# Narrow attention: one reciprocal for each sum, repeated and spread by TensorE, with a fourth early unit of keys and values and a new order of the narrow slots

## The chip, the cores and the metric

The kernel runs on the 8 NeuronCores of one Trainium2 chip. Each core computes 8 of the 64 sequences (512 tokens); the cores do not talk to each other. The metric is the device time in microseconds of the slowest core; the median of three runs before is 415.8 us (415.76 to 416.28).

## What is computed

Tokens x and a context, both 64 sequences of 64 tokens by 256 features, go through a stack of layers, each of which adds to x:

```
L0: x += tanh(gate) * attention(x, layernorm(ctx))            16 heads of 16, no bias
L1: x += attention(layernorm(x), ctx) + bias                  16 heads of 16, with biases
    x += MLP(layernorm(x))                                    256 -> 1024 -> 256, tanh gelu
L2: x += channel attention(norm(x), norm(ctx))                softmax over the 256 features
L3: x += attention(layernorm(x), ctx with one learned key)    16 heads of 128, twice
    x += MLP(layernorm(x))                                    256 -> 1024 -> 256, erf gelu
attention: softmax(q k^T / sqrt(head size)) v, per head, then the output projection
```

L0 and L1 are the two narrow attentions (heads of 16 features), L3's are the wide ones (heads of 128). The mask input is added to the narrow scores.

## The kernel before

All of it is one function, `cross_attention_stack`, written engine by engine: TensorE, ScalarE, VectorE, GpSimd and SyncE (which starts every transfer) each have their own program, in which they wait on semaphores. Each engine works through its own program in the order in which it is written. Products of precision are made from a high and a low part (`split_products`, L178): three products of fp32r operands for each. Weights come in blocks of 128x1024 (`chain`) and 128x1536 (`kv`), are split by ScalarE (high part, L1032 and L1038) and by VectorE or GpSimd (low part, L1345 and L1781), and stand in two raw and four split slots (`chain`), or one and two (`kv`, L417 and the following).

**Slots.** The narrow stage runs over 22 slots; layer g starts at slot `NARROW_START[g]` (0 and 11). In slot b after its start a layer has VectorE add the mask and find the maxima of sequence b (L1450, L1454), in the same slot GpSimd subtracts them (L1803), in the next ScalarE exponentiates (L1117), and in the one after TensorE transposes the scores (`narrow_turn`, L624) and ScalarE copies them back (L1123). Each second slot from 4 on, `narrow_attend` (L628) makes one tile of 128 tokens (two sequences).

**The sums.** `narrow_attend` multiplies the unnormalised probabilities of a tile twice: with `v_block` (16 matmuls of 64 columns, giving the heads, features in the partitions) and with `ones_pair`, a block of ones (16 more), which gives the sum of each head's row in all 16 of its partitions. Each fp32 matmul is two records in the trace, so each half shows as x32 on L646. `narrow_head_normal` (L1456) takes on VectorE the reciprocal of the whole 128x256 of sums (L1461) and multiplies the heads by it (L1463). From `heads` ScalarE and VectorE make the parts `headT_hi` (L1132, L1134) and `headT_lo` (L1471, L1474), and `narrow_project` makes the output. A bank of the two `head_banks` is used again two tiles later.

**Early keys and values.** The keys and values of the wide attentions depend on the context alone, so TensorE makes them ahead, in pieces (`key_or_value`, L522). A unit is two heads and has four pieces: two of keys (6 matmuls, read by ScalarE, L1049) and two of values (12 matmuls, read by VectorE, L1359). `place_pieces` names by hand the slot of each piece, `place_splits` those of the weight splits, and `FILL`, `SPLIT` and `LOW` hold them (L102 to L149). SyncE goes through the same places in order (L450) and issues the next load where a low part is placed. All pieces share one bank, so each waits for the read of the one before it (L531). Six units fit in the stores: the first `EARLY_UNITS` (3) beside the narrow layers' buffers, the others in memory that is theirs until L1 has ended, for which GpSimd waits (L1790). Before, the narrow slots hold pieces 0 to 11, the MLP piece 12, the channel stage pieces 13 to 19.

**Swapped values.** The values of the odd heads have to change the half of the partitions: ScalarE copies them to `v_here` (L1106), SyncE sends each half across into `v_there` (`swap_values`, L426), and VectorE places them in `v_block` (L1439).

`PE bank L495` is `accumulate`, through which all split products go, so its rows are told apart by their operands: `cT, kv` are pieces, `headT` the output, `xT` and `c0T` queries, keys and values.

## Time and profile before

| | |
|---|---|
| Median of three runs | 415.8 us |
| The profiled execution's own time | 416.86 us |
| Span of its slowest core (core 2), first to last instruction | 415.1 us |
| Spans of the eight cores | 411.2 to 415.1 us |
| TensorE, VectorE, ScalarE, GpSimd busy | 371.8, 258.6, 229.1, 136.7 us |
| TensorE matmuls and loads | 4270 records each |

The stages of the slowest core, by the times of their instructions: load and first norms to 24 us, narrow attentions to 108.5, first MLP to 137, channel attention to 172, wide attentions to 391, second MLP to 415. In the rows below a time is microseconds from the span's start, PE is TensorE's matmuls and PEld its weight loads, DVE is VectorE, ACT ScalarE, POOL GpSimd and SPq the queue of SyncE. "x32" is the number of instructions in a row, and what stands in brackets behind `<-` is what ended an engine's idle time.

### The profile page before, as it was taken

To read this page: it belongs to the slowest core of one execution; us is meant where nothing else is said; L and a number is where in the kernel's file an instruction comes from. 1 tells how busy PE (TensorE), PEld (TensorE's weight loads), DVE (VectorE), ACT (ScalarE), POOL (GpSimd) and SP (SyncE) were. 2 spreads that over 40 slices of the span, in tenths; PEclk is the share of its full clock that TensorE was granted. 3 is DMA by queue.
4 is the path that set the end of the run, shared out by engine and by line. 5 is a ranking of instruction groups with operands and counts; after the bars stand their busy time and mean duration, and the time that the engine had idled before them with its cause. 6 is when DMAs were issued, how large, how long until landed. Compare 5 with 4: busy or idle time off the path is not lost.

```text
span 415.1 us, 10447 instructions; the slowest of 8 cores (411.2 to 415.1 us)
## 1 busy us (share of the span) xinstructions
PE 371.8 (90%) x4270; PEld 323.3 (78%) x4270; DVE 258.6 (62%) x529; ACT 229.1 (55%) x432; POOL 136.7 (33%) x185
## 2 busy tenths in 40 slices
PE   6787878768999888889999999999899999999897
PEld 5775766658899655668988989898579898789797
DVE  6869697797957566646544456437475456664742
ACT  2596733645687465657274374645464554734662
POOL 2384241743041401427442351435173301210300
PEclk9889998998999999999999999999999999999999
DMA  8746131121113310413321303312231011111001
GB/s 199 211 122 217 54 108 45 28 77 52 53 51 114 99 44 0 150 53 130 128 78 52 128 2 134 122 53 77 77 105 52 2 52 52 53 54 52 0 2 51
DMA packets 9999, 32.51 MB, mean 78 GB/s; under 512 B 1440, under 2 KB 3168, under 8 KB 9952
## 3 DMA queue, kind: packets, MB, share of 16 engines
q1 hardware_dynamic: 9952, 31.85, 24.2%
q8 instruction: 34, 0.56, 0.6%
q14 instruction: 13, 0.11, 0.1%
HBM read 30.27 MB, written 0.52 MB: 74 GB/s over the span
## 4 chain that ended last, share of the span: by engine, by line
PE 60%; DVE 18%; issue 8%; ACT 7%; POOL 3%; DMA 2%; SPq 0%; POOLq 0%; ACTq 0%; DVEq 0%
PE bank L495 32%; PE bank L915 8%; PE bank L741 6%; PE bank L868 4%; PE bank L895 3%; DVE inv_heads L1461 2%; DVE x_norm L1388 2%; DMA columns<-in_columns 2%; PE bank L881 1%; POOL rstd L1758 1%; DVE stats L1373 1%; ACT spare_heads L1259 1%; POOL probs L1803 1%; PE bank L798 1%; ACT chain_hi L1032 1%
## 5 line engine op out<-in xcount | busy, mean ns | idle before, releaser
L1825 POOL TENSOR_TENSOR probs_wide<-exp_wide,inv_sum 128x256 f32<-128x256 f32 x32 | 20.6, 645 | 93.3 <-DVE inv_sum L1634 93.3
L1345 DVE TENSOR_TENSOR chain_lo<-chain_raw,chain_hi 128x1024 fp32r<-128x1024 f32 x28 | 36.8, 1316 | 14.3 <-ACT chain_hi L1032 14.2
L1781 POOL TENSOR_TENSOR kv_lo<-kv_raw,kv_hi 128x256 fp32r<-128x256 f32 x44 | 35.5, 838 | 28.5 <-ACT kv_hi L1038 28.5
L495 PE MATMUL bank<-xT_hi,chain_hi 128*128 128x256 f32 (+1 forms) x148 | 39.8, 351 | 3.0 <-ACT q_wide L1237 2.5
L495 PE MATMUL bank<-xT_lo,chain_hi 128*128 128x256 f32 (+1 forms) x148 | 37.1, 333 | 1.1 <-DVE xT_lo L1402 0.9
L495 PE MATMUL bank<-xT_hi,chain_lo 128*128 128x256 f32 (+1 forms) x148 | 36.6, 329 | 0.0
L1622 DVE TENSOR_REDUCE row_max<-bank 128x4 f32<-128x260 f32 x32 | 13.3, 414 | 37.4 <-PE bank L868 37.4
L1237 ACT ACTIVATE q_wide<-bank,columns 128x512 f32<-128x512 f32 x32 | 22.0, 687 | 25.5 <-PE bank L495 24.0
L1758 POOL TENSOR_TENSOR rstd<-rstd,minus_half 128x2 f32<-128x2 f32 x14 | 10.2, 728 | 74.4 <-DVE rstd L1381 74.4
L495 PE MATMUL bank<-kv_hi,cT_hi 128*128 128x256 f32 x128 | 27.3, 295 | 7.1 <-DVE late_store L1359 2.9
L1032 ACT ACTIVATE chain_hi<-chain_raw 128x1024 fp32r<-128x1024 f32 x28 | 29.4, 1049 | 6.9 <-DMA chain_raw<-in_chain 6.4
L1243 ACT ACTIVATE exp_wide<-exp_wide 128x260 f32<-128x260 f32 x32 | 13.5, 421 | 32.0 <-DVE exp_wide L1625 31.7
L495 PEld LDWEIGHTS bank<-xT_hi,chain_hi 128*128 128x128 f32 x148 | 23.6, 193 | 6.6 <-issue 5.3
L495 PEld LDWEIGHTS bank<-xT_lo,chain_hi 128*128 128x128 f32 x148 | 25.0, 191 | 4.6 <-DVE xT_lo L1402 1.9
L1803 POOL TENSOR_TENSOR probs<-probs,row_max 128x512 f32<-128x512 f32 x16 | 18.3, 1148 | 31.0 <-DVE row_max L1454 30.9
L495 PEld LDWEIGHTS bank<-kv_hi,cT_hi 128*128 128x128 f32 x128 | 20.0, 189 | 10.2 <-DVE late_store L1359 3.8
L495 PEld LDWEIGHTS bank<-xT_hi,chain_lo 128*128 128x128 f32 x148 | 25.2, 191 | 2.6
L495 PE MATMUL bank<-kv_hi,cT_lo 128*128 128x256 f32 x128 | 25.7, 282 | 0.0
L495 PE MATMUL bank<-kv_lo,cT_hi 128*128 128x256 f32 x128 | 25.7, 282 | 0.0
L1641 DVE SCALAR_TENSOR_TENSOR head_lo<-bank,columns,head_hi 128x256 fp32r<-128x256 f32 x52 | 21.6, 477 | 6.2 <-ACT head_hi L1259 5.6
L495 PE MATMUL bank<-cT_hi,kv_hi 128*128 128x512 f32 x64 | 21.5, 417 | 1.6 <-DVE early_store L1359 1.6
L1049 ACT ACTIVATE early_store<-bank,columns 128x512 f32<-128x512 f32 x18 | 12.3, 685 | 18.0 <-PE bank L495 18.0
(192 smaller groups left out, 1013.7 us busy)
## 6 DMA issues: line engine op xcount, KB each, us to landing
chain_raw<-in_chain SPq DMA_DIRECT2D x28, 512.0 KB, 3.8
kv_raw<-in_kv SPq DMA_DIRECT2D x11, 768.0 KB, 4.4
contexts<-in_kv SPq DMA_DIRECT2D x5, 768.0 KB, 4.4
v_there<-v_here SPq DMA_DIRECT2D x8, 128.0 KB, 3.0
rows<-in_rows SPq DMA_DIRECT2D x1, 640.0 KB, 8.1
contexts<-in_ctx SPq DMA_DIRECT2D x2, 256.0 KB, 2.9
x_norm<-in_xT SPq DMA_DIRECT2D x1, 512.0 KB, 8.3
early_store<-in_ctxT SPq DMA_DIRECT2D x1, 512.0 KB, 10.6
```

The source lines that it names most:

```text
L495: mm = pe.matmul(to, stationary(left, k), moving(right, k), start=(n == 0 and k == 0), stop=(n == len(parts) - 1 and k == depth - 1))
L741: mm = pe.matmul(bank[:, first:first + D], left[:, at % HIDDEN_DEPTH, i * HALF + t * P:i * HALF + (t + 1) * P], right[:, (2 * j + i) % 4, ...
L868: mm = pe.matmul(score_banks[0][HALVES[t % 2], at:at + KEYS], q_wide[:, h % 2, t * P + j * SEQ:t * P + (j + 1) * SEQ], key_store(u)[:, h % ...
L915: mm = pe.matmul(wide_out_banks[s][:, u * D:(u + 1) * D], left[:, t * P:(t + 1) * P], right[:, h % 4, :], start=(h == 0 and u == 0 and k = ...
L1032: nc.scalar.activation(chain_hi[:, b % CHAIN_SLOTS, :], chain_raw[:, b % CHAIN_RAW, :], ACT.Identity).then_inc(chain_high, 1)
L1237: nc.scalar.activation(q_wide[:, h % 2, :], front[0][:, :], ACT.Identity, bias=col(f"bq_w{i}", h)).then_inc(front_read[0], 1)
L1345: nc.vector.tensor_tensor(chain_lo[:, at, :], chain_raw[:, b % CHAIN_RAW, :], chain_hi[:, at, :].bitcast(F32), ALU.subtract).then_inc(chai ...
L1641: last = nc.vector.scalar_tensor_tensor(out=of_sequence(low, j), in0=bank.rearrange("p (t n) -> p t n", n=SEQ), scalar=col(f"bias_v_w{i}", ...
L1758: nc.gpsimd.tensor_tensor(rstd[:, part], rstd[:, part], minus_half[:, 0:1].broadcast_to([P, HALF_TILES]), ALU.pow).then_inc(rstd_done, 1)
L1781: last = nc.gpsimd.tensor_tensor(kv_lo[:, at, part], raw_of(u)[:, part], kv_hi[:, at, part].bitcast(F32), ALU.subtract)
L1803: nc.gpsimd.tensor_tensor(probs[:, at, :, :], probs[:, at, :, :], top, ALU.subtract).then_inc(shifted, 1)
L1825: nc.gpsimd.tensor_tensor(probs_wide[:, h % 2, :, :], exp_wide[:, h % 2, :, 0:SEQ], inv, ALU.mult).then_inc(w_normed, 1)
```

## The change

It has three parts, made together.

*The sums.* They are now computed with the probabilities as the stationary operand and `own_half` (128x2, which keys belong to which of the two heads) as the moving one: 32 matmuls of 2 columns a tile, which give 16 sums for each of 128 tokens, tokens in the partitions. ScalarE copies the unnormalised heads out of the bank (`narrow_head_copy`). VectorE inverts 128x16 and repeats each value 16 times (`narrow_head_invert`), TensorE transposes the 128x256 back into the bank with two transposes (`narrow_spread`), and VectorE multiplies in place (`narrow_head_normal`). `own_half` is made by a reduction of the identity on VectorE; the three memsets of `ones_pair` on GpSimd go.

*A fourth early unit.* `EARLY_UNITS` is 4. To make room `v_there` is halved, so a swap waits for the placing of the one before it, and `c0T_hi` shares its memory with later buffers.

*A new order.* 15 pieces stand in the narrow slots, one in the MLP, four in the channel stage; the splits are placed anew. In slots 11 and 21 of TensorE `narrow_spread` of a layer's last tile stands behind the slot's pieces; VectorE inverts it in slots 10 and 21 and multiplies at the start of slot 11 and, in slot 21, behind `turned_low`.

In the diff a line with an engine's name only says where the following lines stand.

```diff
-EARLY_UNITS = 3
+EARLY_UNITS = 4
...
-place_pieces(0, "narrow", [6, 8, 9, 10, 11, 12, 13, 16, 18, 19, 20, 21])
-place_pieces(12, "mlp0", [9])
-place_pieces(13, "channel", [1, 1, 2, 3, 5, 6, 7])
+place_pieces(0, "narrow", [4, 4, 7, 9, 10, 11, 12, 13, 13, 16, 17, 18, 19, 20, 21])
+place_pieces(15, "mlp0", [1])
+place_pieces(16, "channel", [1, 3, 5, 8])
+place_splits("kv", 0, "narrow", [1, 5, 9, 18], [1, 5, 9, 19])
+place_splits("kv", 4, "mlp0", [3], [4])
+place_splits("kv", 5, "channel", [5], [9])
+place_splits("chain", 2, "narrow", [1, 2, 7, 11, 16], [3, 4, 7, 20, 21])
+place_splits("chain", 7, "mlp0", [0, 6, 7], [1, 7, 7])
+place_splits("chain", 10, "channel", [8], [9])
-place_splits("kv", 0, "narrow", [1, 8, 13])
-place_splits("kv", 3, "mlp0", [3, 9])
-place_splits("kv", 5, "channel", [8])
-place_splits("chain", 2, "narrow", [2, 4, 7, 13, 20], [4, 5, 9, 18, 21])
-place_splits("chain", 7, "mlp0", [2, 6, 6])
-place_splits("chain", 10, "channel", [9])
...
-        ones_pair = sbuf("ones_pair", [P, PAIR_COLUMNS])
+        own_half, inv_spread = sbuf("own_half", [P, 2]), sbuf("inv_spread", [P, HEADS, NHD])
-        inv_sum, inv_heads = sbuf("inv_sum", [P, NARROW_DEPTH, QH * 2]), sbuf("inv_heads", [P, HALF])
+        inv_sum, inv_heads = sbuf("inv_sum", [P, NARROW_DEPTH, QH * 2]), sbuf("inv_heads", [P, HEADS])
...
 SyncE, swap_values(g, f)
                 sp.wait_ge(v_copied, 2 * g + f + 1)
-                if g:
-                    sp.wait_ge(v_placed, f + 1)
+                wait_count(sp, v_placed, 2 * g + f)
                 for s in range(2):
-                    sp.dma_start(v_there[HALVES[s], tiles], v_here[HALVES[1 - s], tiles]).then_inc(v_swapped[f], 16)
+                    sp.dma_start(v_there[HALVES[s]], v_here[HALVES[1 - s], tiles]).then_inc(v_swapped[f], 16)
...
 TensorE, narrow_attend(g, t)
-                for total in range(2):
-                    for half in range(2):
...
+                for half in range(2):
+                    for m in range(KT):
+                        first = m * P + half * SEQ
+                        for j in range(QH):
+                            pe.matmul(head_banks[tile % 2][j * PAIR_COLUMNS:(j + 1) * PAIR_COLUMNS, first:first + SEQ],
+                                      v_block[:, 2 * t + half, m * QH + j, :],
+                                      probsT[:, (2 * t + j // 2) % NARROW_DEPTH, m * 2 + j % 2, half * SEQ:(half + 1) * SEQ],
+                                      start=True, stop=True)
+                for m in range(KT):
+                    for j in range(QH):
+                        first = HALF + m * 2 * QH + 2 * j
+                        for rows in range(0, P, PAIR_COLUMNS):
+                            mm = pe.matmul(head_banks[tile % 2][rows:rows + PAIR_COLUMNS, first:first + 2],
+                                           probsT[:, (2 * t + j // 2) % NARROW_DEPTH, m * 2 + j % 2, rows:rows + PAIR_COLUMNS],
+                                           own_half[:, :], start=True, stop=True)
                 mm.then_inc(attended, 1)
+
+            def narrow_spread(g, t):
+
+                tile = TILES * g + t
+                pe.wait_ge(head_repeated, tile + 1)
+                for m in range(KT):
+                    mm = pe.transpose(head_banks[tile % 2][:, HALF + m * P:HALF + (m + 1) * P],
+                                      inv_spread[:, m * 2 * QH:(m + 1) * 2 * QH, :].rearrange("p h n -> p (h n)"), ident[:, :])
+                mm.then_inc(head_spread, 1)
...
 TensorE, narrow(), for each layer g
                         if slot - start in range(4, UNITS + 4, 2):
                             narrow_attend(g, (slot - start - 4) // 2)
+                        if slot - start in (5, 7, 9):
+                            narrow_spread(g, (slot - start - 5) // 2)
                         if 0 <= slot - start - 2 < UNITS:
                             narrow_turn(g, slot - start - 2)
...
 ScalarE, in slots start + 4, + 6, + 8 ahead of narrow_read_turned, and at the end of slots 10 and 21
+            def narrow_head_copy(g, t):
+                tile = TILES * g + t
+                act.wait_ge(attended, tile + 1)
+                if g:
+                    act.wait_ge(heads_low, t // HALF_TILES + 1)
+                nc.scalar.activation(heads[:, :, t * P:(t + 1) * P],
+                                     head_banks[tile % 2][:, 0:HALF].rearrange("p (m n) -> p m n", m=KT),
+                                     ACT.Identity).then_inc(head_copied, 1)
...
 VectorE, narrow_head_invert ahead of narrow_find_max of slots start + 5, + 7, + 9, narrow_head_normal behind it
+            def narrow_head_invert(g, t):
+
+                tile = TILES * g + t
+                dve.wait_ge(head_copied, tile + 1)
+                nc.vector.reciprocal(inv_heads[:, :], head_banks[tile % 2][:, HALF:HALF + HEADS]).then_inc(head_inverted, 1)
+                dve.wait_ge(head_inverted, tile + 1)
+                nc.vector.tensor_copy(inv_spread[:, :, :], inv_heads[:, :].rearrange("p (h a) -> p h a", a=1).broadcast_to(
+                    [P, HEADS, NHD])).then_inc(head_repeated, 1)
+
             def narrow_head_normal(g, t):
 
                 tile, bank = TILES * g + t, head_banks[(TILES * g + t) % 2]
-                dve.wait_ge(attended, tile + 1)
-                wait_count(dve, head_normal, tile)
-                nc.vector.reciprocal(inv_heads[:, :], bank[:, HALF:]).then_inc(head_inverted, 1)
-                dve.wait_ge(head_inverted, tile + 1)
-                nc.vector.tensor_tensor(heads[:, :, t * P:(t + 1) * P], bank[:, 0:HALF].rearrange("p (m n) -> p m n", m=KT),
-                                        inv_heads[:, :].rearrange("p (m n) -> p m n", m=KT), ALU.mult).then_inc(head_normal, 1)
+                dve.wait_ge(head_spread, tile + 1)
+                nc.vector.tensor_tensor(heads[:, :, t * P:(t + 1) * P], heads[:, :, t * P:(t + 1) * P],
+                                        bank[:, HALF:].rearrange("p (m n) -> p m n", m=KT), ALU.mult).then_inc(head_normal, 1)
...
 VectorE, ahead of narrow()
+            dve.wait_ge(ident_ready, 2)
+            nc.vector.tensor_reduce(own_half[:, :], ident[:, :].rearrange("p (b n) -> p b n", n=SEQ), AX.X,
+                                    ALU.add).then_inc(halves_marked, 1)
...
 GpSimd, ahead of narrow()
-            pool.wait_ge(given_low, 4)
-            nc.gpsimd.memset(ones_pair[:, :], 0.0).then_inc(ones_set, 1)
-            for j, part in enumerate(HALVES):
-                pool.wait_ge(ones_set, 1 + j)
-                nc.gpsimd.memset(ones_pair[part, j * NHD:(j + 1) * NHD], 1.0).then_inc(ones_set, 1)
-            pool.wait_ge(ones_set, 3)
```

## Rows read from the trace of the kernel before

**Rows 1.** The page: span, and busy time (share) and instructions by engine.

```profile
span 415.1 us, 10447 instructions; the slowest of 8 cores (411.2 to 415.1 us)
...
PE 371.8 (90%) x4270; PEld 323.3 (78%) x4270; DVE 258.6 (62%) x529; ACT 229.1 (55%) x432; POOL 136.7 (33%) x185
```

**Rows 2.** Stretches: length, busy PE, PEld, DVE, ACT, POOL; granted clock, DMA share, GB/s.

```profile
24.00:108.50 84.50, 66.12 (x933) 54.36 (x929) 67.58 (x109) 48.30 (x89) 35.50 (x41) 0.94 0.26 81
108.50:137.00 28.50, 28.50 (x219) 26.37 (x220) 18.89 (x36) 20.68 (x37) 6.79 (x9) 1.00 0.31 98
137.00:172.00 35.00, 28.85 (x186) 21.16 (x185) 23.74 (x64) 20.10 (x52) 10.43 (x15) 1.00 0.08 28
```

**Rows 3.** Waits of TensorE, 24 to 108.5 us: in all, times, longest.

```profile
PE bank L624 <- ACT probs L1117: 4.3, 3, 1.8
PE bank L646 <- ACT probsT L1123: 3.9, 3, 3.0
```

**Rows 4.** Chain of waits, 24 to 109 us: start, us, engine and line.

```profile
35.31 1.68 DVE inv_heads L1461
...
83.18 1.43 PE bank L495 x12
...
89.77 1.77 DVE inv_heads L1461
...
104.33 1.76 DVE inv_heads L1461
```

**Rows 5.** Order of time, 86 to 109 us: start, us, instruction, idle before.

```profile
93.46 0.65 PE L646 MATMUL bank<-probsT,v_block 128*32 128x64 f32 x32 [2.98 <-ACT probsT L1123]
```

**Rows 6.** Order of time, 18.5 to 30 us.

```profile
23.66 0.12 POOL L1869 MEMSET ones_pair<- 128x32 f32 x1
...
23.84 0.27 POOL L1872 MEMSET ones_pair<- 64x16 f32 x2
24.17 0.69 DVE L1450 SCALAR_TENSOR_TENSOR probs<-bank,mask_bias 128x512 f32<-128x512 f32 x1 [0.50 <-PE bank L615]
```

**Rows 7.** Groups of VectorE, 24 to 108.5 us: busy, mean ns, idle before.

```profile
L1461 DVE RECIPROCAL inv_heads<-bank 128x256 f32<-128x256 f32 x8 | 14.0, 1748 | 0.0
...
L1454 DVE TENSOR_REDUCE row_max<-probs 128x8 f32<-128x512 f32 x14 | 9.6, 686 | 0.5
...
L1463 DVE TENSOR_TENSOR heads<-bank,inv_heads 128x256 f32<-128x256 f32 x8 | 3.4, 424 | 0.3
```

**Rows 8.** A group of VectorE, 137 to 172 us.

```profile
L1581 DVE RECIPROCAL inv_sum<-row_sum 128x2 f32<-128x2 f32 x8 | 1.2, 154 | 0.0
```

**Rows 9.** A group of ScalarE, 137 to 172 us.

```profile
L1206 ACT ACTIVATE channel_probs<-bank,row_max 128x256 f32<-128x256 f32 x16 | 7.5, 472 | 13.1 <-DVE row_max L1575 13.1
```

**Rows 10.** Order of time, 62 to 87 us.

```profile
81.49 0.65 PE L646 MATMUL bank<-probsT,v_block 128*32 128x64 f32 x32
...
81.96 0.63 PE L646 MATMUL bank<-probsT,ones_pair 128*32 128x64 f32 x32
...
82.52 0.66 PE L624 MATMUL bank<-ident,probs 128*128 128x128 f32 x4
...
82.93 0.48 PE L495 MATMUL bank<-kv_hi,cT_hi 128*128 128x256 f32 x2
```

**Rows 11.** Chain of waits, 133 to 176 us.

```profile
135.96 1.60 PE bank L495 x6
...
156.74 1.69 PE bank L495 x12
```

**Rows 12.** Waits of TensorE, 137 to 172 us.

```profile
PE bank L495 <- ACT late_store L1049: 1.5, 2, 0.8
PE bank L495 <- DVE late_store L1359: 1.4, 2, 0.9
```

**Rows 13.** Order of time, 30 to 62 us.

```profile
30.87 1.11 SPq L433 DMA_DIRECT2D v_there<-v_here  x2
...
38.83 1.36 DVE L1439 COPY v_block<-v_there 64x256 f32<-64x256 f32 x2
```

More of the change, by code:

```diff
@@ L639, in narrow_attend @@
                 wait_count(pe, head_normal, tile - 1)
-                for total in range(2):
-                    for half in range(2):
-                        for m in range(KT):
-                            first = total * HALF + m * P + half * SEQ
-                            for j in range(QH):
-                                pair = m * QH + j
-                                mm = pe.matmul(head_banks[tile % 2][j * PAIR_COLUMNS:(j + 1) * PAIR_COLUMNS, first:first + SEQ],
-                                               ones_pair[:, :] if total else v_block[:, 2 * t + half, pair, :],
-                                               probsT[:, (2 * t + j // 2) % NARROW_DEPTH, m * 2 + j % 2, half * SEQ:(half + 1) * SEQ],
-                                               start=True, stop=True)
@@ L662, in narrow @@
                         fill("narrow", slot)
+                        narrow_spread(0, 3)
                     elif slot == 14:
@@ L707, in narrow @@
                         fill("narrow", slot)
+                        narrow_spread(1, 3)
             def expand(n, step):
@@ L1147, in narrow @@
                             narrow_heads_high(g, 0)
+                        if slot - start in (4, 6, 8):
+                            narrow_head_copy(g, (slot - start - 4) // 2)
                         if 0 <= slot - start - 2 < UNITS:
```

32 lines of the change are left out of this document (19 added, 13 removed).

## The prediction

> **What bounds the kernel now.** I read the page first: TensorE is busy 90% of the 415.1 us span, the next engine, VectorE, 62% [rows 1]. What can be won lies where TensorE idles, so the second view is the busy time by stretch [rows 2]. The narrow attention (24 to 108.5 us) holds 66.12 us of TensorE in 84.5, so 18.4 us of idle, and VectorE is busy 67.58 us there, a little more than TensorE itself. The first MLP after it (28.5 us) has TensorE busy throughout. The channel stage (137 to 172 us) holds 28.85 us of it in 35.0, so 6.2 idle. The change touches only these three.
>
> The third view says what TensorE waits for in the narrow stage [rows 3]: 4.3 us for exponentiated scores and 3.9 us for the copy of the turned ones. These come late because VectorE, which finds the maxima, is late. The chain of waits confirms it [rows 4]: six of the eight reciprocals of 128x256 are on it with nearly their whole length, the first at 35.31 with 1.68 us, the last at 104.33 with 1.76, 10.3 us in all. A single case shows the mechanism [rows 5]: the reciprocal at 89.77 holds back the heads, ScalarE stands at them, the turned copy waits behind ScalarE, and TensorE idles 2.98 us ahead of its attention.
>
> So the narrow stage is bound by VectorE and by the hops that hang on it, with TensorE close behind; the MLP by TensorE alone.
>
> **The change, term by term.**
>
> *The memsets of GpSimd.* Three memsets of ones_pair run from 23.66 to 24.11 directly ahead of the first shift of the scores [rows 6], and the row maxima have been there since before. Without them the shift starts about 0.5 us earlier. VectorE gains a reduction of 128x128 ahead of its loop; a reduction of four times its size takes 0.69 us [rows 7], and VectorE idles 0.50 us for scores in that place [rows 6], so I cost it at nothing (if that idle is gone, 0.2). Bounds 0 to -0.5, taken: -0.5.
>
> *The reciprocals.* Removed: eight of 1.748 us [rows 7]. Added for each: a reciprocal of 128x16, a copy that repeats it over 128x256, and the multiplication stays at 0.424. The reciprocal is priced from two rows, 1748 ns for 256 elements and 154 ns for 2 [rows 7, 8]: about 6.3 ns an element, so 0.24 us for 16. The repeated copy isn't in the trace; at most it costs what the two-operand operation of the same size does, 0.42, at least nothing. I take 0.42. So 0.66 replaces 1.75, and 1.09 us is saved each time. On the six that are on the chain, with the 10.3 us there, the gain is 10.3 - 6 x 0.66 = 6.3 us. Bounds: 0 (the work behind is late for another reason) and 8 x 1.09 = 8.7 (all eight).
>
> *ScalarE's copy of the heads.* Eight of 128x256 from a bank, at the 0.472 us of the like-sized rows of the channel stage [rows 9]: 3.8 us more on an engine that is busy 48.3 of 84.5 us [rows 2]. It lies between the attention and the read of the turned scores; that read mostly waits for TensorE's transposes anyway (which TensorE issues behind the same attention). Cost nothing; if ScalarE's cover goes, up to 3.8.
>
> *TensorE's own added work.* The sums were 16 matmuls of 64 columns per tile, two records each; they take 0.47 us, like the 16 for the values (81.49 to 81.96, then 0.56 to the next group at 82.52) [rows 10]. Now they are 32 matmuls of 2 columns. By columns streamed they would all but vanish (-0.47 a tile); by matmuls and by stationary loads, since each still loads 32 columns, they double (+0.47). I take +0.47, because the loads fill the whole of the present block: 8 x 0.47 = 3.8 us more, with -3.8 as the other end. The two added transposes of 128x128: four take 0.41 us (82.52 to 82.93) [rows 10], so 0.21 a tile and 1.7 in all. The Trainium skill, TensorEngine Tiling (Array Packing), section Instruction Overhead, has a rule against this edit: every matmul carries some 60 cycles, and one with a free size of 1 is as slow as one with 60. By that rule the narrow operands save nothing and the total is the one given here; without it the total would be lower by up to 7.5 us of TensorE work. No row before has two-column matmuls in this form, so the trace neither agrees nor disagrees yet.
>
> *The pieces moved.* Twelve key and value pieces are in the narrow stage, one in the MLP and seven in the channel stage; afterwards 15, one and four. Three pieces come into the narrow stage, two keys at 1.43 us [rows 4] and a value at 1.60 [rows 11]: 4.5 us. Their reads go along, two on ScalarE and one on VectorE at about 0.7 each, and a fourth weight split on GpSimd, which is busy only 35.5 us of the 84.5 [rows 2].
>
> Together TensorE gets 3.8 + 1.7 + 4.5 = 10.0 us more in the narrow stage. The idle time there was 18.4, of which 6.3 + 0.5 vanish with the first two terms; 11.6 us are left to take in 10.0. They are scattered, and some stand at the start and the end of the stage where no piece is placed. I let half go into idle time and half onto the path: +5.0. Bounds 0 and +10.0. Narrow stage: -0.5 - 6.3 + 5.0 = -1.8 us.
>
> *The channel stage.* Four of the seven pieces are on its chain, the first at 135.96 with 1.60 us and the last at 156.74 with 1.69, 6.4 us in all [rows 11], and TensorE idles 1.5 + 1.4 us more because the pieces wait for each other's reads of the one bank [rows 12]. Seven pieces at 1.5 and the 2.9 of waits make 13.4 us; three sevenths are 5.8. What comes next is VectorE's maxima and normalisation, late next at once, so I take two thirds: -4.0. Bounds 0 and -5.8.
>
> *What I cost at nothing.* The MLP keeps one piece and three chain splits; its one term would be a split that comes late. On SyncE the second swap of values now waits for the first placing: it was issued at 30.87 and would be some 2 us later, and its own placing ran only at 38.83 [rows 13], so of 8.0 us ahead of the placing 6 are left; behind it stand the load of the rows and a weight block, which nobody needs in that time. In the second layer's first swap SyncE stands behind a load that waits for a weight split; its placing is three slots later. The new order makes piece 12 wait for GpSimd's fourth split: if it comes late, about 1 us. The stores of unit 3 no longer wait for the end of the layer, which is what lets pieces 12 to 14 stand there.
>
> **Sum.** -1.8 - 4.0 = -5.8 us. The profiled execution took 416.86 us (span 415.1 and 1.8 around it), which would become 411.1; it is 1.06 above the median of the runs, so against 415.8 the forecast is 410.0 us.
>
> **The rivals.**
> 1. *TensorE becomes the bound of the narrow stage.* All 10.0 us come onto the path: -0.5 - 6.3 + 10.0 - 4.0 = -0.8, 415.0 us. For it: 66.1 + 10.0 = 76 of a stage of 84.5. Against it: 11.6 us of idle are left.
> 2. *The round trip stalls TensorE, and it gets slower.* TensorE's queue is in order, and narrow_spread stands ahead of the next transposes of scores; it waits for ScalarE's copy, VectorE's reciprocal and the repeat. Uncovered that is 0.47 + 0.66 = 1.13 us a tile, eight times 9.0: 415.8 - 5.8 + 9.0 = 419.0. It decides from 5.8 / 8 = 0.73 us a tile on. For it: a late VectorE already costs TensorE 2.98 us in one place through ScalarE's queue [rows 5], and here it would do so directly. Against it: VectorE has less to do, and TensorE mostly waits at that place for the exponentials already [rows 3].
> 3. *More than forecast.* The reciprocals on the chain and three pieces with their waits count fully, and most of TensorE's extra work goes into idle: -0.5 - 6.3 + 2.5 - 5.8 = -10.1, 405.7. For it: the MLP shows that TensorE can run without a gap [rows 2]. It would also save some of the stretches at 1.2 GHz (granted clock 0.94 of 2.4 GHz over the narrow stage [rows 2]).
> That the change doesn't do what it says would be a small reciprocal as long as a big one; the 154 ns row excludes it [rows 8].
>
> **The numbers.** Forecast case (-3 to -8) 0.48, rival 1 0.20, rival 2 0.14, rival 3 0.18. A measurement of this kernel tells about 0.2%, 0.8 us, from no change. Faster: 0.48 + 0.18 + 0.12 of rival 1 = 0.78; within: 0.06; slower: 0.14 + 0.02 = 0.16. The range takes in the forecast case, rival 1 and the most of rival 3, and leaves rival 2 and the far end of 3 out: 404.5 to 416.5.
>
> **What would show it.** Eight reciprocals of about 0.24 us and copies under 0.45 in the groups of VectorE; narrow stage near 82.7 us with TensorE busy 74 to 76 of it; 32 two-column matmuls in about 0.94 us; TensorE waiting at its inv_spread transposes under 0.3 us each; channel stage near 31 us with four pieces. Wrong would be a narrow stage as long as before or longer, waits of over 0.7 us at those transposes, or a channel stage that stays at 35.

## The result, and the profile after

Over nine executions of each kernel the changed kernel takes 414.46 us (412.75 to 415.35), the one before 416.07 (414.55 to 416.53), a ratio of 0.9958 with a 95% interval of 0.994 to 0.9977. That is 1.75 us less (0.0042 x 416), where 5.8 were forecast. Each ratio below is against runs of the kernel before made on the same chip beside it, and a difference of ratios times 416 us is given in us. Executions in which the cores of one die ran at a lower granted clock and took longer are left out of the ratios.

The page of the changed kernel, its profiled execution taking 414.89 us; it answers to [rows 1]:

```profile
span 413.1 us, 11004 instructions; the slowest of 8 cores (409.4 to 413.1 us)
...
PE 376.0 (91%) x4542; PEld 328.1 (79%) x4542; DVE 247.4 (60%) x538; ACT 231.9 (56%) x440; POOL 136.8 (33%) x182
```

VectorE has 11.2 us less to do (258.6 to 247.4), TensorE 4.2 more. The stretches, in the columns of [rows 2]:

```profile
24.00:108.50 84.50, 70.38 (x1213) 58.49 (x1206) 56.66 (x113) 50.87 (x95) 39.60 (x46) 0.94 0.28 86
108.50:137.00 28.50, 27.26 (x215) 25.71 (x215) 17.71 (x37) 18.29 (x34) 6.81 (x9) 1.00 0.23 80
137.00:172.00 35.00, 30.20 (x203) 22.31 (x202) 25.36 (x69) 24.49 (x59) 6.17 (x9) 1.00 0.27 91
```

In the first, VectorE went from 67.58 to 56.66 us busy and TensorE from 66.12 to 70.38, in a stage that now ends later. VectorE is no longer as busy as TensorE, yet the time hardly fell: what VectorE saved became waiting. The waits, 24 to 110.5 us (in all, times, longest):

```profile
ACT heads L1148 <- PE bank L651: 8.3, 5, 3.2
...
DVE heads L1499 <- PE bank L661: 4.9, 3, 3.4
...
DVE inv_heads L1490 <- ACT heads L1148: 4.4, 5, 1.2
...
PE bank L643 <- ACT probsT L1140: 3.7, 3, 1.9
PE bank L494 <- ACT early_store L1066: 3.3, 3, 1.8
...
PE bank L623 <- ACT probs L1134: 1.5, 2, 1.1
...
PE bank L661 <- DVE inv_spread L1492: 0.3, 1, 0.3
```

TensorE's wait for exponentials fell from 4.3 to 1.5 us, as a faster VectorE should make it; its wait for the turned copy stayed (3.9, now 3.7) [rows 3]; one for the read of a piece is new (3.3). VectorE has two waits in the new round trip, 9.3 us together, which before it did not have. TensorE itself stands at the spread for 0.3 us only. The groups of the new steps, and ScalarE's copy, same stretch:

```profile
L1492 DVE COPY inv_spread<-inv_heads 128x256 f32<-128x256 f32 x8 | 5.1, 638 | 0.3
L1499 DVE TENSOR_TENSOR heads<-heads,bank 128x256 f32<-128x256 f32 x8 | 3.3, 414 | 4.9 <-PE bank L661 4.9
...
L1490 DVE RECIPROCAL inv_heads<-bank 128x16 f32<-128x16 f32 x8 | 2.0, 256 | 4.5 <-ACT heads L1148 4.4
```

```profile
L1148 ACT ACTIVATE heads<-bank 128x256 f32<-128x256 f32 x8 | 3.1, 384 | 8.3 <-PE bank L651 8.3
```

The reciprocal is 256 ns, as forecast (0.24 us), where it was 1748 [rows 7]. One round in order of time shows the rest:

```profile
34.02 0.65 PE L643 MATMUL bank<-probsT,v_block 128*32 128x64 f32 x32
...
34.49 0.72 PE L651 MATMUL bank<-own_half,probsT 128*32 128x2 f32 x64
...
35.15 0.66 PE L623 MATMUL bank<-ident,probs 128*128 128x128 f32 x4
35.28 0.38 ACT L1148 ACTIVATE heads<-bank 128x256 f32<-128x256 f32 x1 [3.16 <-PE bank L651]
35.70 0.26 DVE L1490 RECIPROCAL inv_heads<-bank 128x16 f32<-128x16 f32 x1 [1.08 <-ACT heads L1148]
...
35.99 0.29 DVE L1492 COPY inv_spread<-inv_heads 128x256 f32<-128x256 f32 x1
...
37.58 1.22 PE L494 MATMUL bank<-cT_hi,kv_hi 128*128 128x512 f32 x2 [1.78 <-ACT early_store L1066]
...
40.31 0.63 PE L661 MATMUL bank<-ident,inv_spread 128*128 128x128 f32 x2
...
40.98 0.42 DVE L1499 TENSOR_TENSOR heads<-heads,bank 128x256 f32<-128x256 f32 x1 [3.38 <-PE bank L661]
```

The repeated values are in memory at 36.28, but TensorE's transposes run at 40.31: the second piece of slot 4 stands ahead of them in its queue, itself 1.78 us late. VectorE stands 3.38 us at the multiplication. A part of that is the clock: the piece takes 2.73 us (37.58 to 40.31), where one of its kind took 1.48 at a granted clock of 1.00 (143.26 to 144.74). Here the granted clock was 0.53, so nearly all of the stretch was at 1.2 GHz (in the columns of [rows 2]):

```profile
38.50:41.00 2.50, 2.50 (x9) 1.92 (x9) 0.02 (x1) 0.45 (x1) 0.22 (x1) 0.53 0.86 287
```

The two-column matmuls take 0.66 us to the next group (34.49 to 35.15), where the 64-column ones took 0.56 (81.96 to 82.52) [rows 10].

Two smaller steps. GpSimd's first shifts start without the memsets, at 23.59 (in the order of time of GpSimd and VectorE; before, the memsets ran until 24.11 [rows 6]):

```profile
23.59 2.06 POOL L1846 TENSOR_TENSOR probs<-probs,row_max 128x512 f32<-128x512 f32 x2
...
24.39 0.69 DVE L1480 SCALAR_TENSOR_TENSOR probs<-bank,mask_bias 128x512 f32<-128x512 f32 x1 [0.50 <-PE bank L614]
```

And piece 12 comes late by the wait that the prediction named, GpSimd's fourth split (order of time, 88 to 107 us):

```profile
100.89 0.73 PE L494 MATMUL bank<-cT_hi,kv_hi 128*128 128x512 f32 x2 [1.15 <-POOL kv_lo L1824]
```

The swap's new wait did no harm, as costed: in place of [rows 13] the second swap is issued at 30.41 and placed at 41.32 (order of time of SyncE and VectorE, 30 to 60 us):

```profile
30.41 1.11 SPq L432 DMA_DIRECT2D v_there<-v_here  x2
...
41.32 0.58 DVE L1469 COPY v_block<-v_there 64x256 f32<-64x256 f32 x2
```

In the channel stage TensorE no longer waits for the read of a piece (1.5 and 1.4 us in [rows 12]). The chain there, 135 to 174 us, holds two stretches of pieces where it held four [rows 11], and VectorE in between:

```profile
146.20 0.60 DVE row_max L1615
...
149.35 1.39 PE bank L494 x6
...
160.29 1.43 PE bank L494 x12
```

**Landmarks.** Fixed stretches don't follow a stage that moves, so three starts are taken in each trace, the median of its eight cores: the first transposes of the scores, the first channel scores, the first wide scores. The middle column holds narrow attention and MLP, the last the channel stage. Four pieces moved across the first channel scores: piece 12, which stood in an MLP step behind them, and three of the channel stage's own.

| us | first transposes | to the channel scores | to the wide scores |
|---|---|---|---|
| before | 25.0 | 106.7 | 44.6 |
| changed | 24.6 | 113.7 | 35.8 |

So the channel stage gave 8.8 us and the memsets 0.4, and narrow attention and MLP took 7.0 back. The narrow stage became longer, which the prediction had named as a sign of being wrong.

### The profile page after: what moved, and what is told of

Same layout as the page of the kernel before. It is cut to its first block, busy times and chain, and to the rows that moved or that the text cites. A ratio compares the mean times of both kernels' runs of the same rounds, so it can differ in the third digit from the quotient of the medians.

```text
span 413.1 us, 11004 instructions; the slowest of 8 cores (409.4 to 413.1 us)
## 1 busy us (share of the span) xinstructions
PE 376.0 (91%) x4542; PEld 328.1 (79%) x4542; DVE 247.4 (60%) x538; ACT 231.9 (56%) x440; POOL 136.8 (33%) x182
## 4 chain that ended last, share of the span: by engine, by line
PE 66%; DVE 12%; ACT 10%; issue 7%; POOL 3%; DMA 2%; SPq 0%; ACTq 0%; DVEq 0%; POOLq 0%
PE bank L494 35%; PE bank L932 9%; PE bank L758 6%; PE bank L885 4%; PE bank L912 3%; DMA chain_raw<-in_chain 2%; PE bank L898 1%; ACT chain_hi L1049 1%; DVE x_norm L1418 1%; ACT kv_hi L1055 1%; POOL rstd L1801 1%; DVE stats L1403 1%; PE bank L623 1%; PE bank L643 1%; ACT probs L1134 1%
## 5 line engine op out<-in xcount | busy, mean ns | idle before, releaser
L1824 POOL TENSOR_TENSOR kv_lo<-kv_raw,kv_hi 128x256 fp32r<-128x256 f32 x44 | 35.8, 845 | 40.4 <-ACT kv_hi L1055 40.4
L1801 POOL TENSOR_TENSOR rstd<-rstd,minus_half 128x2 f32<-128x2 f32 x14 | 10.2, 731 | 71.9 <-DVE rstd L1411 71.9
L1066 ACT ACTIVATE early_store<-bank,columns 128x512 f32<-128x512 f32 x24 | 16.5, 687 | 21.9 <-PE bank L494 21.9
L1389 DVE TENSOR_TENSOR early_store<-bank,kv_shift 128x512 f32<-128x512 f32 x24 | 16.5, 688 | 18.9 <-PE bank L494 18.9
L494 PE MATMUL bank<-cT_hi,kv_hi 128*128 128x512 f32 x64 | 22.5, 433 | 5.0 <-ACT early_store L1066 2.6
```

Source lines behind the costliest of these rows:

```text
L494: mm = pe.matmul(to, stationary(left, k), moving(right, k), start=(n == 0 and k == 0), stop=(n == len(parts) - 1 and k == depth - 1))
L1066: nc.scalar.activation(key_store(u)[:, i, :, 0:SEQ], bank_of_piece(PIECES * u + i)[:, :].rearrange("p (b n) -> p b n", n=SEQ), ACT.Identit ...
L1824: last = nc.gpsimd.tensor_tensor(kv_lo[:, at, part], raw_of(u)[:, part], kv_hi[:, at, part].bitcast(F32), ALU.subtract)
```

## The experiments

"Leaves out" names the part of the computation that a kernel lacks; where nothing is said, nothing is.

**The halves of the change.** `recip16` is the kernel before with a reciprocal over 16 columns; the other inverses are a constant, set once, so it leaves out the division by the sums for most features.

```diff
-                nc.vector.reciprocal(inv_heads[:, :], bank[:, HALF:]).then_inc(head_inverted, 1)
+                nc.vector.reciprocal(inv_heads[:, 0:HEADS], bank[:, HALF:HALF + HEADS]).then_inc(head_inverted, 1)
```

> The kernel before, with the eight reciprocals over 16 columns in place of 256 (1.75 to about 0.25 us each); the heads are multiplied by a constant for the rest, so it leaves out most of the division. If the reciprocals on the chain were the bound (the forecast): the 10.3 us on the chain shrink to 1.5, so about 8 us faster, 407 to 409. If other work stands right behind them: 1 to 4 us faster. The rest of the kernel is unchanged, so the time from the first transposes of scores to the first channel scores (106.7 us, median of the cores) should carry all of it.

`sums_only` is the changed kernel with the old `place_pieces` and `place_splits`, `order_only` the changed kernel with the old sums (matmuls of ones, 128x256 reciprocal, no copy, no spread). Both keep the halved `v_there` and the fourth early unit's memory.

> The changed kernel with the old order of pieces and splits (12, 1 and 7 pieces): the new sums alone. Theory A (the reciprocals are worth what the forecast said and the four pieces moved take it back): 3 to 5 us faster than before, 411 to 413. Theory B (the reciprocals were never worth it, since the round trip or the work behind them takes their place): within 1 us of the kernel before.

> The kernel before with the new order and the fourth early unit, and its own sums of ones and big reciprocals. Theory A: the narrow stage grows by the four pieces (6 us) and more, the channel stage loses 8 to 9, so 1 to 3 us faster than before or the same. Theory B: the order is what gives the whole 1.6 us of the change, so 1 to 2 us faster. If VectorE's load of the big reciprocals makes the new order worse, it is slower than before by 1 to 4 us, and the two parts need each other.

| kernel | us | ratio, 95% | to the channel scores | to the wide scores |
|---|---|---|---|---|
| recip16 | 407.56 | 0.9797, 0.9785 to 0.981 | 98.0 | 44.6 |
| sums_only | 419.55 | 1.0085, 1.0072 to 1.0098 | 109.8 | 44.6 |
| order_only | 410.64 | 0.9865, 0.985 to 0.9881 | 109.6 | 35.8 |

The two halves have opposite signs. The order and the fourth unit alone bring 5.6 us, about the channel stage's 8.8 less the 2.9 that the narrow stage and MLP take. The new sums alone make the kernel 3.5 us slower, although the short reciprocal by itself is worth 8.4: everything else in them costs 12.0 us. In the changed kernel the sums cost 3.9 (0.9958 against 0.9865). How they cost in the old order its waits show, 24 to 110 us:

```profile
PE bank L661 <- DVE inv_spread L1492: 4.0, 5, 1.8
PE bank L643 <- ACT probsT L1140: 3.8, 4, 2.2
...
DVE v_block L1469 <- DMA v_there<-v_here: 3.7, 1, 3.7
```

```profile
33.79 0.69 PE L661 MATMUL bank<-ident,inv_spread 128*128 128x128 f32 x2 [1.81 <-DVE inv_spread L1492]
34.06 0.87 PEld L623 LDWEIGHTS bank<-ident,probs 128*128 128x128 f32 x4
34.27 1.06 PE L623 MATMUL bank<-ident,probs 128*128 128x128 f32 x4
```

The second fence is its order of time, 30 to 50 us. With no piece between the attention and the spread TensorE itself stands at the spread, 4.0 us in all in that stretch's waits and 1.81 here, and the next transposes of scores behind it. VectorE also waits 3.7 us for a swap of values there, which it does not do in the changed kernel or in `order_only`. What share of the 3.5 us that has was not separated.

**Taking the round trip apart.** `order_recip16` sets the floor: `order_only` with the edit of `recip16`, leaving out the same.

> The kernel before with the new order and the fourth early unit, and its reciprocals over 16 columns in place of 256 (most of the division is left out). If what the order brings (5.3 us) and what the long reciprocals cost (8.4 us) add up: 402 to 403. If the narrow stage is bound by TensorE once the pieces are there: 405 to 408.

`no_spread` is the changed kernel without `narrow_spread` (it leaves out bringing the reciprocals to the heads' layout), `no_head_copy` also without ScalarE's copy, `no_repeat` also without the repeating copy:

```diff
 no_spread
-                dve.wait_ge(head_spread, tile + 1)
+                dve.wait_ge(head_repeated, tile + 1)
...
-                                        bank[:, HALF:].rearrange("p (m n) -> p m n", m=KT), ALU.mult).then_inc(head_normal, 1)
+                                        inv_spread[:, :, :].rearrange("p (m h) n -> p m (h n)", m=KT), ALU.mult).then_inc(head_normal, 1)
 no_head_copy, further
-                dve.wait_ge(head_copied, tile + 1)
+                dve.wait_ge(attended, tile + 1)
...
-                nc.vector.tensor_tensor(heads[:, :, t * P:(t + 1) * P], heads[:, :, t * P:(t + 1) * P],
+                nc.vector.tensor_tensor(heads[:, :, t * P:(t + 1) * P], bank[:, 0:HALF].rearrange("p (m n) -> p m n", m=KT),
```

> The changed kernel without the sixteen transposes of narrow_spread: VectorE multiplies the heads by the repeated inverses as they stand (tokens in the partitions, so the division is by the wrong sums). Theory A (the hop over TensorE in the middle of VectorE's queue is what costs, VectorE waits 4.9 us in all for it): 4 to 7 us faster than the changed kernel, 408 to 410. Theory B (only TensorE's added work costs): the 1.7 us of the transposes, 412 to 413. Theory C (the hop over ScalarE's copy is what costs): 1 to 3 us faster.

> The same, and also without ScalarE's eight copies of the heads: VectorE inverts right behind the attention and multiplies out of the bank. What is left of the new sums is the 32 two-column matmuls, the short reciprocal and the repeat. Theory A: within 1 us of no_spread. Theory C: 3 to 6 us faster than no_spread. If neither hop matters the result stays within 1 us of no_spread and both are near 413.

> no_head_copy (409.7 us) without the eight repeating copies on VectorE, whose multiplication reads two of the sixteen inverses broadcast (it leaves out the right division). Against order_recip16 (406.0) only the 32 two-column matmuls in place of the 16 of ones, and the place of the reduction, are different. If the repeats (5 us of VectorE in all) make up the difference: 406 to 407. If the two-column matmuls do: it stays near 409.5.

`normal_ahead` is `no_repeat` with the multiplication directly behind the reciprocal, ahead of the slot's maxima, as in the kernel before; `multiply_behind` is `order_recip16` with it moved behind them.

> The kernel without ScalarE's copy, spread and repeat (no_repeat, 409.6 us) is 3.6 us longer than the new order with the old matmuls of ones and the short reciprocal (order_recip16, 406.0 us). Only two things tell them apart: the two-column matmuls, and the multiplication behind the maxima of a slot rather than directly behind the reciprocal. Here no_repeat has the multiplication directly behind the reciprocal again; it leaves out what no_repeat does. If the place of the multiplication cost it: ratio 0.974 to 0.978 (405.5 to 407). If the two-column matmuls cost it: 0.983 to 0.986, as no_repeat.

> The counterpart: order_recip16 (old matmuls of ones, reciprocal of 16 columns, which leaves out most of the division) with the multiplication moved behind the maxima of the slot, as the changed kernel has it. If the place of the multiplication cost the 3.6 us: ratio 0.983 to 0.986 (409 to 410). If the two-column matmuls did: 0.975 to 0.978, as order_recip16.

| kernel | us | ratio, 95% | against the row above |
|---|---|---|---|
| changed | 414.46 | 0.9958, 0.994 to 0.9977 | |
| no_spread | 413.43 | 0.9943, 0.9924 to 0.9963 | -0.6, within the intervals |
| no_head_copy | 409.66 | 0.9843, 0.981 to 0.9875 | -4.2 |
| no_repeat | 409.56 | 0.9841, 0.9815 to 0.9867 | -0.1 |
| normal_ahead | 407.62 | 0.9785, 0.9767 to 0.9803 | -2.3 |
| multiply_behind | 406.52 | 0.9759, 0.9744 to 0.9773 | -1.1 |
| order_recip16 | 405.97 | 0.9764, 0.9734 to 0.9794 | +0.2, within |

From the first row to the last it is 8.1 us, of which the short reciprocal gives 4.2 back in this order (0.9865 to 0.9764) and leaves the 3.9. The copy is the largest step. At the reciprocal VectorE waits 4.8 us for the copy in `no_spread` and still 2.4 us, for the attention, in `no_head_copy` (24 to 110 us). So the copy lengthened that wait by 2.4 us, and the 4.2 are more than the wait. The spread's transposes, for which VectorE waited 4.9 us, are worth only 0.6: a wait is not a price.

The last four kernels form a square. The two-column matmuls cost 0.9 us with the multiplication ahead of the maxima (0.9785 against 0.9764) and 3.4 with it behind them (0.9841 against 0.9759), where their own time on TensorE gives 8 x 0.1 = 0.8. The place of the multiplication cost 2.3 us with them and nothing with the matmuls of ones. The four were timed on three chips, each beside the kernel before. The expectation for `normal_ahead` pointed at the place of the multiplication, the one for `multiply_behind` at the matmuls. What shows is that the two act together, and why stays open.

**Is it the copy's work?** `scalar_work` adds to `order_only` eight activations of 128x256 from a constant in the same places (only the multiplication, which writes over their output, waits for them), `scalar_hop` the copy from the bank, for which the long reciprocal then waits:

```diff
 scalar_hop
-                dve.wait_ge(attended, tile + 1)
+                dve.wait_ge(head_copied, tile + 1)
```

> order_only (410.6 us) with eight copies of 128x256 added on ScalarE in the places of the changed kernel's head copies, behind the same wait for the attention, but out of a constant in the memory; VectorE inverts as before, without waiting for them. If ScalarE's work and its wait in its own queue, ahead of the copy of the turned scores, make up the cost of the copy (3.8 us between no_spread and no_head_copy): 2 to 4 us slower than order_only. If it costs only because VectorE has to wait for it: the same as order_only within 1 us.

> The same, with the copies out of the bank and VectorE's long reciprocals waiting for them, as the changed kernel's order of bank readers asks. If the hop is what costs: 3 to 5 us slower than order_only and more than 2 slower than scalar_work. If it is ScalarE's own queue: within 1 us of scalar_work.

410.06 us, 0.9845 (0.9824 to 0.9866), and 410.46, 0.986 (0.9843 to 0.9877), against 0.9865: no cost. And that although VectorE waits for the copy as much as in the changed kernel (3.9 us and 4.4); the waits of `scalar_hop`, 24 to 110 us:

```profile
DVE inv_heads L1471 <- ACT heads L1129: 3.9, 4, 1.1
```

So beside the long reciprocal neither the copy's 0.38 us nor the wait for it has a price. Its price in the changed kernel depends on what stands around it. Adding the copy alone to the short reciprocal of `order_recip16` was not tried, so how much of the 4.2 us it would cost there is not shown.

**Moving the steps.** Four kernels leave nothing out and change only the places of steps. `heads_later` puts ScalarE's `narrow_heads_high(g, 0)` behind the exponentials; `spread_later` puts the spread behind `narrow_turn`; `copy_behind` is `heads_later` in which VectorE inverts first and ScalarE copies in the next slot, so that the spread waits for both; `invert_behind` moves steps of all three engines:

```diff
 TensorE and ScalarE: as spread_later and heads_later
 VectorE
-                        if slot - start in (5, 7, 9):
-                            narrow_head_invert(g, (slot - start - 5) // 2)
                         if 0 <= slot - start < UNITS:
                             narrow_find_max(g, slot - start)
                         if slot - start in (5, 7, 9):
-                            narrow_head_normal(g, (slot - start - 5) // 2)
-                        if slot == start + 7:
-                            narrow_heads_low(g, 0)
-                        elif slot == start + 8:
+                            narrow_head_invert(g, (slot - start - 5) // 2)
+                        if slot == start + 8:
...
                         fill("narrow", slot)
+                    for g, start in enumerate(NARROW_START):
+                        if slot - start in (5, 7, 9):
+                            narrow_head_normal(g, (slot - start - 5) // 2)
+                        if slot == start + 7:
+                            narrow_heads_low(g, 0)
```

> The changed kernel with ScalarE's high part of the heads (first half of each layer) behind the copy of the turned scores and the exponentials of the same slot, no longer ahead of them. TensorE waits 1.9 and 1.5 us for that copy there in the changed kernel. If that wait is on the path: 1 to 3 us faster than the changed kernel (about 412). If the output projection behind it becomes late instead: the same within 1 us.

> The changed kernel with narrow_spread behind the transposes of the scores of its slot, no longer ahead of them. If TensorE's wait at narrow_spread (0.3 us in the changed kernel, 4.0 with the old order) holds the scores back: 0.5 to 2 us faster than the changed kernel. If it is VectorE that is held, waiting for the spread sums: 0 to 2 us slower, since they come 0.4 us later each time.

> The changed kernel with the two readers of the bank in the other order: VectorE inverts the sums as soon as the attention is done, ScalarE's copy comes behind that in the next slot (5, 7, 9), TensorE's spread waits for both, and the high part of the heads is behind the exponentials as in heads_later (413.6). If the copy costs because it stands ahead of the inversion and of the turned copy: 1 to 3 us faster than heads_later. If the hops only change places: the same within 1 us, or slower, since TensorE's spread now waits for ScalarE.

> The changed kernel with each hop given something to cover it: VectorE inverts behind the maxima of its slot and multiplies behind the slot's value piece, TensorE spreads behind the transposes of scores, ScalarE makes the high part behind the exponentials. Theory: VectorE's waits for ScalarE and TensorE (8 us in all) mostly vanish, 2 to 5 us faster than the changed kernel, 409.5 to 412.5. If the chain from the attention to the projection gets too long instead, slower by up to 3.

| kernel | us | ratio, 95% | against changed |
|---|---|---|---|
| heads_later | 413.56 | 0.9941, 0.9926 to 0.9957 | -0.7, within |
| spread_later | 415.33 | 0.9971, 0.9951 to 0.9992 | +0.5, within |
| copy_behind | 420.71 | 1.011, 1.0093 to 1.0127 | +6.3 |
| invert_behind | 410.99 | 0.9874, 0.9856 to 0.9892 | -3.5 |

The waits of `invert_behind`, 24 to 110 us:

```profile
PE bank L643 <- ACT probsT L1140: 1.2, 2, 1.0
...
DVE heads L1499 <- PE bank L661: 5.0, 5, 2.8
...
DVE inv_heads L1490 <- ACT heads L1148: 1.0, 2, 0.5
```

and of `copy_behind`, 24 to 112 us:

```profile
DVE heads L1500 <- PE bank L662: 10.8, 6, 3.8
...
PE bank L662 <- ACT heads L1149: 4.6, 3, 2.0
```

With the very same instructions, the new sums cost 0.4 us over `order_only` in the one order (0.9874 against 0.9865), 3.9 in the second and 10.2 in the third. In `invert_behind` VectorE has its maxima to do while ScalarE copies, and the wait for the copy falls from 4.4 to 1.0 us; TensorE's wait for the turned copy falls from 3.7 to 1.2. VectorE's wait for the spread is 5.0 us as before (4.9), so that one was not what cost.

By time, moving ScalarE's or TensorE's step alone did nothing that can be told. But in the profiled execution of `heads_later` (412.73 us, the fastest of its six) TensorE waits only 1.7 us for the turned copy, and the middle stretch of the landmarks is 110.8 us, where it is 113.7 in the changed kernel and 109.5 in `invert_behind`. So ScalarE's step may have a share, and what VectorE's places do alone was not tried.

A part of the difference goes with the clock. In the changed kernel TensorE stands 1.92 us at one attention, and of the stretch behind it, 50 to 60 us, in which it is nearly always busy, a part is at 1.2 GHz; in `invert_behind` no wait for the turned copy is longer than 1.0 us, and 50 to 60 us are at 2.4 GHz throughout. That a shorter wait is what keeps the clock up was not tested by itself. The wait and the stretch of the changed kernel, then the stretch of `invert_behind`:

```profile
50.09 0.65 PE L643 MATMUL bank<-probsT,v_block 128*32 128x64 f32 x32 [1.92 <-ACT probsT L1140]
```

```profile
50.00:60.00 10.00, 9.91 (x156) 9.73 (x157) 5.29 (x15) 4.36 (x10) 0.70 (x1) 0.83 0.22 79
```

```profile
50.00:60.00 10.00, 9.79 (x162) 8.99 (x162) 7.52 (x21) 5.50 (x11) 2.06 (x3) 1.00 0.18 54
```

A granted clock of 0.83 over 10 us is 3.4 us at 1.2 GHz, so about 1.7 us of lost work, an estimate. From 42 to 108 us the granted clock is 0.97 on all eight cores of the changed kernel, 1.00 on all of `invert_behind`, `heads_later` and `recip16`, 0.97 to 1.00 in `order_only`, and between 0.92 and 1.00 in `copy_behind`. The kernel before has 0.95 to 0.97, so this bears on the comparisons between the variants more than on the result itself.

**Two misses.** The late second piece of slot 4 (1.78 us above) invited `after_4_6`, which puts it in slot 6, and `order_4_6`, the same with the old sums:

```diff
-place_pieces(0, "narrow", [4, 4, 7, 9, 10, 11, 12, 13, 13, 16, 17, 18, 19, 20, 21])
+place_pieces(0, "narrow", [4, 6, 7, 9, 10, 11, 12, 13, 13, 16, 17, 18, 19, 20, 21])
```

> The changed kernel with piece 1 in slot 6 in place of slot 4. In the changed kernel TensorE's spread of the first tile stands behind that piece, which waits 1.8 us for the read of piece 0, and VectorE stands 3.4 us at the multiplication. If the in-order hops are what costs: 1.5 to 3.5 us faster than the changed kernel. If not: the same within 1 us.

> order_only (410.6 us) with the same move of piece 1. TensorE waits 1.8 us for the read of piece 0 there too, but no engine stands behind it. If only the hops make such a wait dear: within 1 us of order_only; if the wait itself is on the path: 1 to 2 us faster, about 409.

415.57 us, 0.9992 (0.9977 to 1.0007), and 410.41, 0.9862 (0.9845 to 0.9878): a longest wait taken away gained nothing. With the new sums it was rather a loss of 1.4 us: the piece had covered the round trip, and without it TensorE stands 2.2 us at the spread (24 to 110 us) in place of 0.3. `order_heads_later`, which is `heads_later` on the old sums, gave 410.68, 0.9865 (0.985 to 0.988), the same as `order_only`.

> order_only with ScalarE's high part of the heads behind the copy of the turned scores and the exponentials of its slot. The move took 0.9 us off the changed kernel; if its wait for VectorE's multiplication holds the scores here too (the long reciprocals make it later), 1 to 3 us faster than order_only, 408 to 409.5; if the output projection becomes late, the same or slower by 1.

## Why the prediction missed

The time of 414.46 us is 4.5 above the forecast of 410.0; the gain was 1.75 us (0.4%) instead of 5.8 (1.4%). It lies in the range and has the sign forecast, but not for the reasons given: by its own terms the forecast gave the sums -4.05 (-0.5 - 6.3 + half of the 5.5 of TensorE's added work) and the order -1.75 (half of 4.5, less 4.0). Measured they are +3.9 and -5.6. The errors, 8.0 us too good on the one and 3.9 too bad on the other, cancelled in part, and that the sign came out right is luck.

**The memsets.** Forecast -0.5, measured -0.4 at the first transposes. Right.

**The reciprocals.** The price was right (0.24 forecast, 0.256 us measured), that of the repeating copy low: 0.42 us forecast, 0.64 in the mean. Shortening them alone is worth 8.4 us in the old order, near the upper bound of 8.7, and 4.2 in the new one, where 6.3 were taken from the chain for both. The two parts of the change draw in part on the same idle time, as the pieces below show, and the sum added them.

**ScalarE's copy, costed at nothing.** This is the step that failed, together with the silence on the rest of the round trip: without the copy the kernel is 4.2 us faster (`no_spread` to `no_head_copy`). The cover that the prediction named for the copy (ScalarE waits for TensorE's transposes anyway) was real, as `scalar_work` and `scalar_hop` show. But it is ScalarE's cover, and the engine that was left bare was VectorE: it waited 4.4 us for the copy and 4.9 for the spread, with maxima queued behind the one and, at 41.32, the placing of the swapped values behind the other. Only the first of these is shown to have cost, and its way to the time is shown in part: the same steps in the places of `invert_behind` are 3.5 us faster. The prediction asked only whether TensorE would wait at the spread. In the changed kernel it does so for 0.3 us in all, since pieces stand ahead of the spread; in the old order it does so for 4.0. So rival 2 (the round trip stalls TensorE, 9.0 us) had the mechanism but named one engine of the two. Its price of 1.13 us a tile is near what everything but the short reciprocal cost, 8.1 / 8 = 1.0 us; the kernel still got faster because the order brought 5.6 us, not 1.75.

**TensorE's two-column matmuls.** Forecast +0.47 us a tile, measured +0.1: 64 records in 0.66 us are 10 ns a record, 21 a matmul, while those of 64 columns were 29 to 35 ns a matmul (0.47 and 0.56 us for 16). Neither end (+3.8, -3.8) was near. That is TensorE's own time; in the whole kernel they cost 0.9 or 3.4 us, by the place of the multiplication. The Trainium skill, TensorEngine Tiling (Array Packing), section Instruction Overhead, gives each matmul some 60 cycles, and a free size of 1 takes as long there as one of 60. An estimate from that page is 25 ns at 2.4 GHz for each of the 32, 0.80 us. The trace does not agree: it has 0.66 us at a granted clock of 0.98 (34.0 to 35.2 us), with two records for each, and two columns cost less than 64 did. The measurement decides.

**The spread's transposes.** 1.7 us of TensorE forecast, of which the sum took half; 0.6 us came off without them, which is within the intervals.

**The pieces.** Half of 4.5 forecast for the narrow stage; 2.9 measured there and in the MLP in `order_only`, with four pieces come ahead of the channel scores. But with the short reciprocal the same move costs 7.0 us there (98.0 in `recip16`, 105.0 in `order_recip16`): once VectorE is relieved, the pieces come onto the path whole. The prices were also given to the wrong kinds: 1.43 us for x12 is a piece of values and 1.60 for x6 one of keys, which changes the 4.5 by 0.2.

**The channel stage.** -4.0 forecast, bounds 0 to -5.8; measured -8.8 (44.6 to 35.8). The forecast counted three pieces gone where four were: piece 12 stood in an MLP step that runs behind the first channel scores, and the stretch at 135.96 in [rows 11] is that piece. Four pieces at 1.5 and the 2.9 of waits are 8.9 us. The deduction of a third for VectorE being late next was unfounded: they came off entire.

**The rivals.** Rival 1 (TensorE becomes the bound, 415.0) names about the right time by other terms. TensorE's added work is 0.8 + 1.7 + 4.5 = 7.0 us at the prices found, not 10.0, and `no_head_copy`, which keeps all of it but the spread, is 4.8 us faster than the changed kernel: that work alone does not make the 414.46. In one thing the rival was right, that the pieces come onto the path whole beside a short reciprocal. Rival 3 (405.7) is near `order_recip16` (405.97), which has the short reciprocal and no round trip, though its terms differ: -10.1 us there, 4.2 and 5.6 here. The stretches at 1.2 GHz that it hoped to save were not saved: the granted clock over the narrow stage is 0.94 before and after.

The experiments point to a version better than the changed kernel: the new order and the fourth unit with the old sums, at 410.4 to 410.6 us, or the new sums in the places of `invert_behind`, 410.99. The kernels at 406 to 408 leave out part of the division and are floors. That the best of both can be had at once was not found: with the order given, the new sums at their best only equal the old ones.

## What to carry to other kernels

When long work on one engine is replaced by short work with hops over others, price each hop as a wait in the queue of the engine that comes next, with what is queued behind it, and not only for the engine that was the bound. Then test it, as a wait in a trace is not its price: here one of 4.9 us was worth 0.6, and a copy whose wait was 2.4 us longer was worth 4.2. Before building, look for what each engine can do while the hop is under way and place it between; the same instructions differed by 9.8 us here between the worst and the best order. And split a change with two parts before judging it: this one was a gain of 5.6 us that carried a loss of 3.9.

## What the chip showed unexpectedly

The copy that repeats 16 values over 128x256 took 0.29 us in some rounds (35.99 above) and up to 1.33 in others. In the changed kernel's trace all four short ones (0.29) had no work of GpSimd beside them, and all four long ones (0.85 to 1.33) had, as this one; order of time of the changed kernel, 88 to 107 us, and that of GpSimd, 100 to 107:

```profile
103.56 1.33 DVE L1492 COPY inv_spread<-inv_heads 128x256 f32<-128x256 f32 x1
```

```profile
103.44 1.30 POOL L1811 TENSOR_TENSOR x<-x,rows 128x512 f32<-128x512 f32 x1 [0.85 <-DVE x_norm L1418]
```

The reciprocal kept its length in all eight rounds (249 to 258 ns). Without the copies (`no_repeat`) the time was the same within the intervals, so no cost of this shows.
